# Second gather layer: 48 gathered rows in flight, ScalarE weights them, one-hots are made eight at once

### Which function is being tuned?

```python
# third layer, on layernorm(x); 100000 weighted edges, and a self-loop for each node
norm = dinv[row_sl] * ew_sl * dinv[col_sl]
xw = h6_all @ W
msgs = xw[col_sl] * norm[:, None]
h7 = jax.ops.segment_sum(msgs, row_sl, num_segments=N) + b
h = jax.nn.relu(h7 @ W1 + b1)
out = h @ W2 + b2
```

### What was edited?

In the second gather layer alone, the ring has 48 rows: 40 lie in the space of the token rows X, whose tiles are now kept in four buffers of two tiles, and 8 in the old ring's space. Semaphores of the ring count rows in fours. ScalarE multiplies each gathered row in place with its edge weight (`weigh_row`); it does so 16 items ahead of the head steps in its program. The one-hots of the layer are plain, eight in one VectorE instruction, as in the first layer, from a row of numbers copied to PSUM bank 7; the sums have five banks for six. The loads of a pair's token rows wait in addition until an earlier pair's rows are stored. The parts of the diff left out put `pair_rows` or `pair_row` in the place of slices of X.

```diff
     ring = view(R, 0, RING * AW).rearrange("p (n a) -> p n a", a=AW)
+    FOUR, ROWS_IN_X, ROWS_IN_R = 4, 40, 8
+    DEEP = ROWS_IN_X + ROWS_IN_R
+
+    def deep_row(i):
+        k = i % DEEP
+        if k < ROWS_IN_X:
+            at = (T - ROWS_IN_X + k) * D
+            return X[:, :, :].rearrange("p t d -> p (t d)")[:, at:at + D]
+        return R[:, (k - ROWS_IN_X) * D:(k - ROWS_IN_X + 1) * D]
+
+    def four_of(i):
+        return i // FOUR % RING
+
+    def fours_in(k, fours):
+        return sum(min(FOUR, ITEMS - FOUR * q) for q in range(k, fours, RING))
     after_ring = 4 * RING * AW
     def space(off, n, dt=F32, parts=P):
         return view(XN, off, n, dt, parts)
 
-    HOT_RING, HOT_LEAD, SECOND_LAG = 8, 4, 2
-    SUM_BANKS = ((0, 1, 2, 4), (0, 1, 4, 5, 6, 7))
+    SECOND_LAG, WEIGHED_AHEAD = 2, 16
+    SUM_BANKS = ((0, 1, 2, 4), (0, 1, 4, 5, 6))
...
+    numbers2 = bank[7][:, 0:P]
+    hot2 = view(R, 4 * ROWS_IN_R * D, 2 * HOTS * P).rearrange("p (n c) -> p n c", c=P)
...
+    XBUFS = 4
+    x_flat = X[:, :, :].rearrange("p t d -> p (t d)")
+    x_pairs = x_flat[:, 0:XBUFS * G2 * D].rearrange("p (n t d) -> p n t d", n=XBUFS, d=D)
+
+    def pair_rows(gi, n):
+        return x_pairs[:, gi % XBUFS, 0:n, :]
+
+    def pair_row(t):
+        return x_pairs[:, t // G2 % XBUFS, t % G2, :]
...
     def ring_loads(l, k):
-        return l * len(range(k, ITEMS, RING)) + (len(range(k % NG, SLOTS0, NG)) if l and k < 2 * NG else 0)
+        ended = len(range(k, ITEMS, RING)) * (l > 0) + fours_in(k, -(-ITEMS // FOUR)) * (l > 1)
+        return ended + (len(range(k % NG, SLOTS0, NG)) if l and k < 2 * NG else 0)
...
+    HOT_BATCHES = -(-ITEMS // HOTS)
+
+    def one_hots(l, b):
         n = min(HOTS, ITEMS - b * HOTS)
         if b >= 2:
-            v.wait_ge(sum_made, (b - 1) * HOTS)
+            v.wait_ge(sum_made, l * ITEMS + (b - 1) * HOTS)
         at = b % 2 * HOTS
-        v.tensor_tensor(hot1[:, at:at + n, :], numbers.unsqueeze(1).broadcast_to([P, n, P]),
+        v.tensor_tensor((hot1, hot2)[l][:, at:at + n, :], (numbers, numbers2)[l].unsqueeze(1).broadcast_to([P, n, P]),
                         dloc[:, b * HOTS:b * HOTS + n].unsqueeze(2).broadcast_to([P, n, P]),
                         ALU.is_equal).then_inc(hots_in, 1)
 
-    def one_hot(i):
-        if i >= HOT_RING:
-            v.wait_ge(sum_made, ITEMS + i - HOT_RING + 1)
-        v.tensor_scalar(onehot[:, i % HOT_RING, :], iota[:, :], dloc[:, i:i + 1], wt[:, i:i + 1],
-                        ALU.is_equal, ALU.mult).then_inc(hot_made, 1)
+    def weigh_row(i):
+        if i % FOUR == 0:
+            k = four_of(i)
+            s.wait_ge(ring_in[k], 16 * (ring_loads(1, k) + fours_in(k, i // FOUR + 1)))
+        s.activation(deep_row(i), deep_row(i), ACT.Copy, scale=wt[:, i:i + 1]).then_inc(row_weighed, 1)
...
     def aggregate_vector(l, width, beside):
         lag = (1, SECOND_LAG)[l]
         if l:
-            for i in range(HOT_LEAD):
-                one_hot(i)
-        else:
-            one_hots(0)
+            vs.then(v.tensor_copy(numbers2, iota[:, :]))
+        one_hots(l, 0)
...
-            if l and i + HOT_LEAD < ITEMS:
-                one_hot(i + HOT_LEAD)
-            if not l and i % HOTS == 1 and (i // HOTS + 1) * HOTS < ITEMS:
-                one_hots(i // HOTS + 1)
+            if i % HOTS == 1 and (i // HOTS + 1) * HOTS < ITEMS:
+                one_hots(l, i // HOTS + 1)
...
     def aggregate_tensor(l, width, beside):
         nbank = len(SUM_BANKS[l])
         for i in range(ITEMS):
-            if l:
-                m.wait_ge(hot_made, i + 1)
-                hot = onehot[:, i % HOT_RING, :]
+            m.wait_ge(hots_in, l * HOT_BATCHES + i // HOTS + 1)
+            hot = (hot1, hot2)[l][:, i % (2 * HOTS), :]
+            if l == 0:
+                m.wait_ge(ring_in[i % RING], 16 * (ring_loads(l, i % RING) + i // RING + 1))
             else:
-                m.wait_ge(hots_in, i // HOTS + 1)
-                hot = hot1[:, i % (2 * HOTS), :]
-            m.wait_ge(ring_in[i % RING], 16 * (ring_loads(l, i % RING) + i // RING + 1))
+                m.wait_ge(row_weighed, i + 1)
             if i >= nbank:
                 m.wait_ge(added, l * ITEMS + i - nbank + 1)
             m.matmul(sum_bank(l, i)[:, 0:width], lhsT=hot,
-                     rhs=ring[:, i % RING, 0:width], start=True, stop=True).then_inc(sum_made, 1)
+                     rhs=deep_row(i) if l else ring[:, i % RING, 0:width], start=True, stop=True).then_inc(sum_made, 1)
             beside(i)
 
     def aggregate_gpsimd(l, table, beside):
...
         else:
             g.wait_ge(table_written, TABLE)
         for i in range(ITEMS):
-            if i >= RING and i % 4 == 0:
-                g.wait_ge(sum_made, l * ITEMS + min(ITEMS, i + 4) - RING)
-            g.indirect_dma_start(ring[:, i % RING, 0:D], None, table,
-                                 IndirectOffsetOnAxis(ap=gidx[:, i:i + 1], axis=0)).then_inc(ring_in[i % RING], 16)
+            rows = DEEP if l else RING
+            if i >= rows and i % FOUR == 0:
+                g.wait_ge(sum_made, l * ITEMS + min(ITEMS, i + FOUR) - rows)
+            g.indirect_dma_start(deep_row(i) if l else ring[:, i % RING, 0:D], None, table,
+                                 IndirectOffsetOnAxis(ap=gidx[:, i:i + 1], axis=0)).then_inc(
+                                     ring_in[four_of(i) if l else i % RING], 16)
...
     def second_scalar(when):
+        s.wait_ge(fields_out_s, 2)
+        for i in range(WEIGHED_AHEAD):
+            weigh_row(i)
         for i in range(head_ends(when)):
+            if i + WEIGHED_AHEAD < ITEMS:
+                weigh_row(i + WEIGHED_AHEAD)
...
                 y.wait_ge(scaled, 2 * (gi - 3) + 2)
+                y.wait_ge(x_stored, 16 * (TOKEN_STORES + gi - 2))
             a, n = pairs[gi]
             rows = rows_d[a * P:(a + n) * P, :].rearrange("(t p) d -> p t d", p=P)
             y.dma_start(own_rows[:, gi % 3, 0:n, :], rows[:, :, 0:D]).then_inc(pair_in[gi % 3], 16)
-            y.dma_start(X[:, a:a + n, :], rows[:, :, D:2 * D]).then_inc(pair_in[gi % 3], 16)
+            y.dma_start(pair_rows(gi, n), rows[:, :, D:2 * D]).then_inc(pair_in[gi % 3], 16)
```

More of the change, by code:

```diff
@@ L200, in build @@
     TURN_BANK, PRODUCT_BANK = 2, 3
-    onehot = space(36864, HOT_RING * P).rearrange("p (n c) -> p n c", c=P)
+    numbers2 = bank[7][:, 0:P]
+    hot2 = view(R, 4 * ROWS_IN_R * D, 2 * HOTS * P).rearrange("p (n c) -> p n c", c=P)
     hot1 = space(0, 2 * HOTS * P).rearrange("p (n c) -> p n c", c=P)
@@ L353, in build @@
     fields_out_v, fields_out_s = sem("fields_out_v"), sem("fields_out_s")
-    hot_made, sum_made, added = sem("onehot_made"), sem("rows_summed"), sem("added")
+    row_weighed, sum_made, added = sem("row_weighed"), sem("rows_summed"), sem("added")
     ring_in = [sem(f"ring{k}") for k in range(RING)]
     def ring_loads(l, k):
-        return l * len(range(k, ITEMS, RING)) + (len(range(k % NG, SLOTS0, NG)) if l and k < 2 * NG else 0)
+        ended = len(range(k, ITEMS, RING)) * (l > 0) + fours_in(k, -(-ITEMS // FOUR)) * (l > 1)
+        return ended + (len(range(k % NG, SLOTS0, NG)) if l and k < 2 * NG else 0)
     middle_in = sem("middle_rows_loaded")
@@ L601, in build, with norm_stats @@
     bn = {"n": 0, "groups": 0}
-    def norm_stats(a, b):
+    def norm_stats(a, b, row=lambda t: X[:, t, :]):
         at = {}
@@ L608, in norm_stats @@
                     v.wait_ge(bn_used, bn["n"] - 3)
-                v.bn_stats(stats[:, bn["n"] % 4, :], X[:, t, :]).then_inc(bn_made, 1)
+                v.bn_stats(stats[:, bn["n"] % 4, :], row(t)).then_inc(bn_made, 1)
                 at[t] = bn["n"]
@@ L631, in norm_finish, with norm_apply @@
                                    ALU.mult).then_inc(shift_ready, 1)
-    def norm_apply(t, to):
-        return v.tensor_scalar(to, X[:, t, :], mv[:, t, 0:1], rstd[:, t:t + 1], ALU.subtract, ALU.mult)
+    def norm_apply(t, to, row=lambda t: X[:, t, :]):
+        return v.tensor_scalar(to, row(t), mv[:, t, 0:1], rstd[:, t:t + 1], ALU.subtract, ALU.mult)
     def find_items_vector():
@@ L748, in take_records_vector @@
         v.wait_ge(fields_out_v, 8)
-    def one_hots(b):
+    HOT_BATCHES = -(-ITEMS // HOTS)
+    def one_hots(l, b):
         n = min(HOTS, ITEMS - b * HOTS)
         if b >= 2:
-            v.wait_ge(sum_made, (b - 1) * HOTS)
+            v.wait_ge(sum_made, l * ITEMS + (b - 1) * HOTS)
         at = b % 2 * HOTS
-        v.tensor_tensor(hot1[:, at:at + n, :], numbers.unsqueeze(1).broadcast_to([P, n, P]),
+        v.tensor_tensor((hot1, hot2)[l][:, at:at + n, :], (numbers, numbers2)[l].unsqueeze(1).broadcast_to([P, n, P]),
                         dloc[:, b * HOTS:b * HOTS + n].unsqueeze(2).broadcast_to([P, n, P]),
                         ALU.is_equal).then_inc(hots_in, 1)
-    def one_hot(i):
-        if i >= HOT_RING:
-            v.wait_ge(sum_made, ITEMS + i - HOT_RING + 1)
```

(26 more changed lines are left out.)

### What does the profiler show before the change?

The page is one execution under the profiler, slowest core; times in us unless marked ns, Lnnn a source line. Parts: engine busy times, 40 slices in busy tenths (PEclk is TensorE's granted clock), DMA queues, the critical chain, the costliest instruction groups (busy, mean ns, idle before and its releaser), DMA issues. The chain is left out here.

```text
span 3347.9 us, 50072 instructions
## 1 busy us (share of the span) xinstructions
PE 2773.3 (83%) x13577; PEld 2041.6 (61%) x13577; DVE 2381.6 (71%) x6179; ACT 1319.3 (39%) x3355; POOL 2177.0 (65%) x2178
## 2 busy tenths in 40 slices
PE   7777777988998879987997777777777777699999
PEld 6444445676777645556885455555555554599998
DVE  6887998999999776656776666666666666554443
ACT  7445666777777444440111011111111111245554
POOL 2777777777777544204665777777777777166666
PEclk9999989999999889998998788778777878799999
DMA  6333333333333445435565344444444445333443
GB/s 208 103 105 104 103 103 107 109 111 110 110 110 110 122 118 154 154 118 159 183 208 154 116 137 136 137 136 136 136 137 136 137 136 119 69 60 64 69 67 58
DMA packets 209866, 405.73 MB, mean 121 GB/s; under 512 B 48293, under 2 KB 131838, under 8 KB 209328
## 3 DMA queue, kind: packets, MB, share of 16 engines
q0 software_dynamic: 124624, 303.07, 34.0%
q1 hardware_dynamic: 83136, 97.49, 8.8%
q10 hardware_dynamic: 1824, 1.84, 0.2%
HBM read 316.98 MB, written 88.96 MB: 121 GB/s over the span
## 5 line engine op out<-in xcount | busy, mean ns | idle before, releaser
L819 PE MATMUL bank<-ring_or_weights,normed 128*128 128x257 f32 (+1 forms) x3320 | 1164.0, 457 | 455.3 <-issue 246.7
L819 PEld LDWEIGHTS bank<-ring_or_weights,normed 128*128 128x128 f32 x3320 | 616.9, 216 | 873.5 <-issue 509.4
L776 DVE TENSOR_TENSOR acc_or_weights<-bank,acc_or_weights 128x257 f32 (+1 forms) x1660 | 700.6, 422 | 412.1 <-PE bank L819 376.0
L833 POOL DMA_INDIRECT ring_or_weights<-gather_table,item_other_node x830 | 799.0, 963 | 256.4 <-issue 217.6
L833 POOL DMA_INDIRECT ring_or_weights<-scaled_and_whole_rows,item_other_node x830 | 791.9, 954 | 255.7 <-issue 227.4
L764 DVE TENSOR_SCALAR normed<-iota_row,item_local_node,item_weight 128x128 f32<-128x128 f32 x830 | 292.0, 352 | 6.1 <-issue 6.1
L1139 ACT ACTIVATE acc_or_weights<-iota_row,ring_or_weights 128x128 f32<-128x128 f32 x782 | 285.0, 391 | 7.0
L2368 POOL DMA_INDIRECT out_rows<-normed x112 | 178.0, 1589 | 124.4 <-DVE normed L2243 101.6
L1063 ACT ACTIVATE normed<-normed,edge_records_by_src 128x64 f32<-128x64 f32 x784 | 207.9, 339 | 58.8 <-DVE normed L1038 56.0
L2326 PE MATMUL bank<-normed 128*128 128x128 f32 x1792 | 221.5, 277 | 0.0
L1077 PEld LDWEIGHTS bank<-normed 128*128 128x128 f32 x1564 | 206.1, 192 | 13.0
(11 more groups left out here) (365 smaller groups left out, 4223.8 us busy)
## 6 DMA issues: line engine op xcount, KB each, us to landing
hidden_rows<-normed SPq DMA_DIRECT2D x49, 512.0 KB, 2.7
ring_or_weights<-gather_table,item_other_node POOLq DMA_INDIRECT x830, 2.8
ring_or_weights<-scaled_and_whole_rows,item_other_node POOLq DMA_INDIRECT x830, 2.8
acc_or_weights<-in_L_ffn_Wd SPq DMA_DIRECT2D x8, 1024.0 KB, 5.7
acc_or_weights<-in_L_ffn_W SPq DMA_DIRECT2D x16, 512.0 KB, 6.9
hidden_rows<-x_rows SPq DMA_DIRECT2D x7, 896.0 KB
gather_table<-normed SPq DMA_DIRECT2D x24, 258.0 KB, 3.4
normed<-scaled_and_whole_rows SPq DMA_DIRECT2D x24, 256.0 KB, 4.7
```

Source lines behind the costliest of these rows:

```text
L776: v.tensor_tensor(into, sum_bank(l, i)[:, 0:width], into, ALU.add).then_inc(added, 1)
L819: m.matmul(sum_bank(l, i)[:, 0:width], lhsT=hot, rhs=ring[:, i % RING, 0:width], start=True, stop=True).then_inc(sum_made, 1)
L833: g.indirect_dma_start(ring[:, i % RING, 0:D], None, table, IndirectOffsetOnAxis(ap=gidx[:, i:i + 1], axis=0)).then_inc(ring_in[i % RING], 16)
```

### How fast was the old version?

| | before |
|---|---|
| time, median of 3 runs | 3345.11 us (3341.37 to 3348.44) |
| profiled execution, its own time | 3349.63 us |
| profiled execution, its span | 3347.9 us |
| TensorE busy | 2773.3 us (83%) |
| VectorE busy | 2381.6 us (71%) |
| ScalarE busy | 1319.3 us (39%) |
| GpSimd busy | 2177.0 us (65%) |
| mean granted clock of TensorE | 0.91 |

### What happened to the run time?

The edit cost 0.56% of the run time.

The changed kernel takes 3363.99 us in the median of 8 runs (3359.74 to 3366.53), the kernel before 3344.5 us (8 runs, 3341.37 to 3348.44). The ratio is 1.0056 with a 95% interval of 1.0045 to 1.0067: slower by 0.56%, about 19 us. The profiled execution of the changed kernel took 3364.22 us. TensorE's mean granted clock was not lower than before (0.92, where it was 0.91), so the clock is not what made the kernel slower.

A forecast was written before the change was run, and what follows sets the result against it. The prediction took GpSimd's gathers to bound the second gather layer. It added 9 us of remaining items to 3345 us, giving 3354 us, less a little for VectorE's lighter tail: 3353 us, range 3340 to 3364 us.

The forecast's parts named there:

- The gathers bound the layer and a deeper ring brings none forward: Second gather layer: GpSimd's 830 gathers, 0.954 us plus 0.308 us gap each, take 1048 us; 48 rows bring no gather forward.
- The saving on VectorE and the cost on ScalarE lie beside the path: Second gather layer: VectorE loses about 292 us of one-hots, ScalarE gains 830 activations of about 0.47 us; neither on the path.
- TensorE will trail by some 13 to 17 rows, from about 5, so that about 10 more items remain: End of second gather layer: ScalarE's order makes TensorE trail the gather by 13 to 17 rows, leaving about 10 more items.
- Each remaining item costs 0.91 us, TensorE's two matmuls: After the last gather: about 10 more items at 2 x 0.457 = 0.91 us each, or 9 us.
- The other side, 28.4 us of real waits, about 3317 us: Second gather layer: GpSimd's 28.4 us put down to TensorE's sums are real waits the ring removes; faster had chance 0.12.

### Why was the prediction right, and what it mis-sized?

The change puts a deep ring under the second gather layer, moves the edge weights from VectorE's one-hots to a ScalarE multiplication of the gathered rows, and makes plain one-hots in eights. It made the kernel 0.56% slower (3344.5 to 3363.99 us). The direction and the mechanism were forecast; the size was not. Some 8 to 9 us were forecast (3353 us) and about 19 came. The measured 3363.99 us lies at the very end of the stated range, 3340 to 3364 us, and that the range just held it is luck. **The main cause is the order of ScalarE's program**: it weighs row i+16, rounded up to a group of four, before it does the head steps of item i (the parts of the small network that follows the sums of a finished pair of tiles). ScalarE waits for its row at the pace of the gathers, TensorE and VectorE wait for ScalarE's head steps, and so both trail the gather by 18.3 items where it was 3.9. At the end of the layer 25 items are left at the last gather, where it was 10, and the next layer waits for their sums. With the lead cut from 16 to 4 items and nothing else changed, the kernel took 1.0009 of the time before; with 32 it took 1.0102, against 1.0056 with 16. So 0.47% of the 0.56% goes with the lead.

Point by point:

- *The gathers bound the layer and a deeper ring brings none forward.* Right. A gather with its gap took 1.26 us before and after (0.954 + 0.308 and 0.951 + 0.308), and with the ring alone changed, weights back on VectorE, the kernel was not faster but took 1.0014 of the time before. The argument for it, that gaps put down to TensorE were as long as those put down to issue, held: the label moved, the gap stayed.
- *The saving on VectorE and the cost on ScalarE lie beside the path.* Right in the main. ScalarE's row took 0.497 us, where 0.47 was taken, and both engines had room. The gathers took 3.7 us less in all (1040.0 us for 1043.7), which was not forecast; with the deep ring alone they took 1043.1 us, so the ring did not do it. Whether the moved weights, the one-hots in eights or chance did is open: the gathers of the first layer, whose code is the same in all these kernels, differ by up to 3.0 us from trace to trace (1049.5 to 1052.5 us).
- *TensorE will trail by some 13 to 17 rows, from about 5, so that about 10 more items remain.* The mechanism was right, the size short, and this is the term that was most mis-sized: 18.3 from 3.9 on average, and 15 more items at the last gather (25 for 10). The forecast had ScalarE 16 to 19 rows behind the gather, groups of four counted, and put TensorE up to three items nearer the gather than that. It is not nearer: with leads of 4, 16 and 32 it trailed by 6.8, 18.3 and 34.4 items, the lead plus 2.3 to 2.8. A row lands 2.8 us after its gather starts, the time of 2.2 gathers, and the forecast left that out; that this is the missing part fits the number but was not isolated.
- *Each remaining item costs 0.91 us, TensorE's two matmuls.* This is the other mis-sized term, though by less. The 0.457 us for a matmul came from a row over both gather layers; in the middle of the second layer it was 0.492 us, 0.98 us for two. In the traces the drain, from the last gather to the last sum, grew by 19 us (34.5 us for 15.6) for 15 more items, 1.26 us each; with other rows for the last 23 items in both kernels, which the last point explains, it grew by 16.6 us (22.4 for 5.8) for 16 more items (20 for 4), 1.04 us each. The measured times give 0.96 us for each item between leads of 16 and 32, and 1.06 us between 4 and 16 with those other rows, both uncertain by about 0.4 us, so they alone do not tell these prices from 0.91 us. Head steps and their waits run in the same stretch, and a price of the matmuls alone leaves them out; how much they add was not isolated. By the traces the sum should have been 15 items at 1.26 us, 19 us, less the 4 us that the gathers won, so 15 us, where 9 was said. The medians lie 19 us apart, as the profiled execution of the kernel before was 5 us over its median.
- *The other side, 28.4 us of real waits, about 3317 us.* It did not come: no run with the deep ring had shorter gathers on its account.
- *Not seen at all: the last 23 items have no edges and read one row 128 times.* Their rows land late. In 20 us of the kernel before, 1.53 MB filled 82.3% of the DMA engines, with a median of 8.9 us from issue to landing; with other rows in the same 20 us 2.09 MB filled 39.5%, and it was 3.0 us. Given other rows, the kernel before took 0.9973 and the changed kernel 1.0015 of the time before. So most of the difference, 0.42% of 0.56%, stays without slow rows. The other 0.14% may be theirs, as a longer lead puts one more wait for late rows ahead of work that is ready; it is not clear of the intervals, each about 0.1% to either side.

The Trainium skill bears on this last point in "DMA: Bandwidth & Descriptors". Its section "Anatomy of one DMA — SWDGE (gpsimd) path" fits a transfer as 2.0 us and its bytes over 436 GB/s; by that a gather of 128 KB takes an estimated 2.3 us. The trace has a median of 2.8 us to landing for gathers over the whole layer, near it, and 8.9 us in the 20 us where all the rows of a gather are one row, which the fit doesn't tell. In its "Rules for kernel authors" the same page of the Trainium skill says, of the access patterns of one DMA, that a source may repeat (a broadcast). The traces show that repeating one row by 128 indices can be dear; what such a gather delivers no run here shows, as all its rows have weight 0.

### What carries over to other kernels?

Where an engine's program weaves work that must wait for the bounding stream into work that others wait for, the order fixes how far everyone trails that stream: count the lead in items, add grouping and landing, and price the drain at its end by all work that is left in it, not by its longest instruction. A deeper buffer helps only where the producer waits for it; gaps of one constant length, as the 0.31 us here under two different labels, were not such waits. And look at what items of padding fetch: indices of zero are a real transfer, and can be the slowest ones.

### What did the hardware show that was not expected?

- Gathers whose 128 indices are all the same row took 2.8 times the DMA engines' time per byte (82.3% for 1.53 MB against 39.5% for 2.09 MB in 20 us), in both kernels; indices of other rows put it right. Only one row, row 0, was tried as the repeated one. The longest landing in the kernel before was 14.7 us, that of the layer's last gather, where the median of its gathers is 2.8 us.
- From first to last, the gathers of the layer took 1043.1 to 1043.8 us in the three kernels where VectorE makes a weighted one-hot for each item, and 1038.2 to 1041.9 us in the five where it makes plain ones in eights and ScalarE weighs the rows. The first layer's gathers, the same code in all eight, took 1049.5 to 1052.5 us. The difference is hardly larger than that spread, and its cause is open.
